# Output projection by tiles, MLP by halves inside the tile loop, and the weights' product with 1/sum on VectorE

## The diff under test

Five things move. The output projection of tile n - 3 is done at the end of slot n in PSUM bank 4, from a ring of two tiles that stands in `ff`, and VectorE adds it to y tile by tile. Shift, layer norm and MLP run by halves of 512 tokens: the first half's layer norm and its first unit stand in slots 8 and 9, the rest behind the loop, with the units ordered by half instead of by chunk. The token shift for the next layer is done by halves as each half of y is complete. The weights of q, k and v are loaded one layer ahead, and those of the output projection by themselves. The product of the weights with 1/sum goes from GpSimd to VectorE, directly behind the reciprocal.

```diff
@@ -188,10 +188,10 @@
...
 p_att = big[:, 0:NT * T].rearrange("p (k t) -> p k t", k=NT)
-ln_t = as_t(big)
-ln_c = big[:, T:2 * T]
+ln_t, ln_c = as_t(rot[:, 0, :]), rot[:, 1, :]
 gelus = big[:, 2 * T:2 * T + 3 * HALF].rearrange("p (i n) -> p i n", i=3)
 ff = sb("ff", [P, PAIRS, T])
+o_ring = ff[:, PAIRS - 1, :].rearrange("p (i h n) -> p i h n", i=2, h=PAIRS)
 v_win = sb("v_win", [P, NT, HEADS, DH])
...
@@ -329,6 +334,11 @@
...
+    def load_qkv(l):
+        sp.dma_start(layer_w[:, 0:INNER], layer_d[l][:, 0:INNER]).then_inc(lw_loaded.sem, 16)
+        sp.dma_start(layer_w[:, INNER:2 * INNER], layer_d[l][:, 2 * INNER:3 * INNER]).then_inc(lw_loaded.sem, 16)
+        sp.dma_start(layer_w[:, 2 * INNER:3 * INNER], layer_d[l][:, WQK_COLS:WQK_COLS + INNER]).then_inc(lw_loaded.sem, 16)
...
@@ -336,20 +346,22 @@
...
             sp.wait_ge(wo_ps.sem, wo_ps.at(li, 0))
...
+            sp.dma_start(layer_w[:, 3 * INNER:], layer_d[l][:, WQK_COLS + INNER:]).then_inc(lw_loaded.sem, 16)
             for i in range(NT):
...
                     sp.dma_start(v_shift[0:DH, shift_slot(i + 1), :, :], v_win[DH:P, i, :, :]).then_inc(v_moved[i % 3].sem, 16)
+                if i == 0:
+                    sp.wait_ge(y_done.sem, y_done.at(li, 0))
+                    sp.dma_start(mlp_w[:, :], mlp_d[l]).then_inc(mlp_loaded.sem, 16)
+            if more or l + 1 < LAYERS:
+                load_qkv((l + 1) % LAYERS)
         sp.wait_ge(out_done.sem, out_done.at(b, 1))
...
     sp.dma_start(x_in[:, :, :], tokens(x_d, 0)).then_inc(x_loaded.sem, 16)
+    load_qkv(0)
     with sp.Fori(0, B - 1) as b:
...
@@ -558,17 +570,16 @@
...
         w2 = mlp_w[:, 2 * HID:].rearrange("p (j d) -> p j d", j=len(CHUNKS))
-        pe.wait_ge(lw_loaded.sem, lw_loaded.at(li, 48))
+        pe.wait_ge(lw_loaded.sem, lw_loaded.at(li, 64))
         if l == 0:
             pe.wait_ge(ao_sb.sem, ao_sb.at(b, 1))
-        pe.wait_ge(y_done.sem, y_done.at(li, 0))
-        pe.wait_ge(shifted.sem, shifted.at(li, 1))
-        pe.wait_ge(copied.sem, copied.at(li, 1))
...
             cols = h_s[:, i * P:(i + 1) * P]
+            if i % 4 == 0:
+                pe.wait_ge(shifted.sem, shifted.at(li, i // 4 + 1))
+                pe.wait_ge(copied.sem, copied.at(li, i // 4 + 1))
             if i:
...
@@ -621,11 +632,62 @@
...
+        def project_out(i):
+            pe.wait_ge(o_sb.sem, o_sb.at(li, i + 1))
+            pe.wait_ge(s_sub.sem, s_sub.at(li, min(i + 3, NT)))
+            if i:
+                pe.wait_ge(y_tile.sem, y_tile.at(li, i))
+            for hp in range(PAIRS):
+                last = mm(ps[:, 4, 0:P], wo[:, hp, :], o_ring[:, i % 2, hp, :], start=(hp == 0), stop=(hp == PAIRS - 1))
+            last.then_inc(wo_ps.sem, 1)
+        def turn_half(c, bank):
+            pe.wait_ge(shifted2.sem, shifted2.at(li, c + 1))
+            pe.wait_ge(copied2.sem, copied2.at(li, c + 1))
+            for t in range(4):
+                last = nc.tensor.transpose(ps[:, bank, t * P:(t + 1) * P], h_s[:, (4 * c + t) * P:(4 * c + t + 1) * P], ident)
+            last.then_inc(lnl_tp.sem, 1)
+        def turn_back(c, bank):
+            pe.wait_ge(lnl_t.sem, lnl_t.at(li, c + 1))
+            for t in range(4):
+                last = nc.tensor.transpose(ps[:, bank, t * P:(t + 1) * P], ln_t[:, 4 * c + t, :], ident)
+            last.then_inc(lnl_ps.sem, 1)
+        def up(u):
+            c, j, (lo, n), banks = unit(u)
+            if j == 0:
+                pe.wait_ge(lnl_c.sem, lnl_c.at(li, c + 1))
+            if u >= 2:
+                pe.wait_ge(up_sb.sem, up_sb.at(li, u - 1))
+            for bank, o in zip(banks, (lo, HID + lo)):
+                last = mm(ps[0:n, bank, :], w1[:, o:o + n], ln_c[:, c * HALF:(c + 1) * HALF], start=True, stop=True)
+            last.then_inc(up_ps.sem, 1)
+        def down(c, bank):
+            pe.wait_ge(up_sb.sem, up_sb.at(li, 3 * c + 3))
+            for j, (lo, n) in enumerate(CHUNKS):
+                last = mm(ps[:, bank, :], w2[0:n, j, :], ff[0:n, j, c * HALF:(c + 1) * HALF],
+                          start=(j == 0), stop=(j == len(CHUNKS) - 1))
+            last.then_inc(down_ps.sem, 1)
...
                 project(n)
+            if n == NT:
+                pe.wait_ge(rotated.sem, rotated.at(li, NT))
+                turn_half(0, 0)
+            if n == NT + 1:
+                turn_back(0, 1)
             if 1 <= n <= NT:
                 turn_qk(n - 1)
+                if n == 1:
+                    pe.wait_ge(y_done.sem, y_done.at(li, 0))
                 if n >= 2:
...
@@ -636,8 +698,13 @@
...
                 pe.wait_ge(qk_sb.sem, qk_sb.at(li, 2 * n))
+                if n >= 4:
+                    pe.wait_ge(y_tile.sem, y_tile.at(li, n - 3))
                 mask_bank(n - 1, 4)
                 scores(n - 1)
+            if n == NT + 1:
+                pe.wait_ge(mlp_loaded.sem, mlp_loaded.at(li, 16))
+                up(0)
             next(aside, None)
...
@@ -883,16 +932,18 @@
...
             act.wait_ge(sim_ps.sem, sim_ps.at(b, n + 1))
-            fn(p_att[:, kt, c * HALF:(c + 1) * HALF], ps[:, (n + 2) % 4, :], ACT.Exp, scale=D ** -0.5).then_inc(sim_exp.sem, 1)
-    def shift(li, b):
+            fn(p_att[:, kt, c * HALF:(c + 1) * HALF], ps[:, n % 4, :], ACT.Exp, scale=D ** -0.5).then_inc(sim_exp.sem, 1)
+    def shift(c, signal):
+        lo = c * HALF + (c == 0)
+        fn(h_s[64:P, lo:(c + 1) * HALF], y[64:P, lo - 1:(c + 1) * HALF - 1], ACT.Copy).then_inc(signal.sem, 1)
+    def middle_part(b, aside):
         act.wait_ge(y_in.sem, y_in.at(b, 1))
-        act.wait_ge(y_done.sem, y_done.at(li, 0))
-        fn(h_s[64:P, 1:T], y[64:P, 0:T - 1], ACT.Copy).then_inc(shifted.sem, 1)
-    def middle_part(b, aside):
-        shift(b * LAYERS, b)
+        act.wait_ge(y_done.sem, y_done.at(b * LAYERS, 0))
+        for c in range(2):
+            shift(c, shifted)
         for m in range(NT):
...
@@ -934,12 +985,35 @@
...
             act.wait_ge(o_ps.sem, o_ps.at(li, i + 1))
-            fn(ff[:, :, i * P:(i + 1) * P], ps[:, 2, :].rearrange("p (h n) -> p h n", h=PAIRS), ACT.Copy).then_inc(o_sb.sem, 1)
+            if i >= 2:
+                act.wait_ge(wo_ps.sem, wo_ps.at(li, i - 1))
+            fn(o_ring[:, i % 2, :, :], ps[:, 2, :].rearrange("p (h n) -> p h n", h=PAIRS), ACT.Copy).then_inc(o_sb.sem, 1)
...
+        def take_norm(c, bank):
+            act.wait_ge(lnl_ps.sem, lnl_ps.at(li, c + 1))
+            fn(ln_c[:, c * HALF:(c + 1) * HALF], ps[:, bank, :], ACT.Identity, bias=lv(l, "ln_b"), scale=lv(l, "ln_g")).then_inc(lnl_c.sem, 1)
+        def gelu(u):
+            c, j, (lo, n), banks = unit(u)
+            act.wait_ge(up_ps.sem, up_ps.at(li, u + 1))
+            if u >= 3:
+                act.wait_ge(up_sb.sem, up_sb.at(li, u - 2))
+            fn(gelus[0:n, u % 3, :], ps[0:n, banks[1], :], ACT.Gelu, bias=lv(l, f"b1g{j}", n)).then_inc(gelu_sb.sem, 1)
+        def shift_mid(c):
+            act.wait_ge(y_tile.sem, y_tile.at(li, 4 * c + 4))
+            if c == 0:
+                act.wait_ge(v_ps2.sem, v_ps2.at(li, NT))
+            shift(c, shifted2)
+        def shift_next(c):
+            act.wait_ge(y_done.sem, y_done.at(li, c + 1))
+            shift(c, shifted)
...
@@ -950,40 +1024,49 @@
...
                 norms(n)
+            if n == NT:
+                rsqrt_of(1, li, lnl_mv, lnl_log, lnl_rstd, 0, 4, 1)
+            if n == NT + 1:
+                take_norm(0, 1)
             next(aside, None)
...
             next(aside, None)
+            if n == NT + 1:
+                gelu(0)
             if n >= 2:
...
             next(aside, None)
...
+            if n == NT - 1:
+                shift_mid(0)
+        next(aside, None)
+        shift_mid(1)
+        next(aside, None)
+        gelu(1)
+        gelu(2)
+        next(aside, None)
+        rsqrt_of(1, li, lnl_mv, lnl_log, lnl_rstd, 4, 8, 2)
+        next(aside, None)
+        take_norm(1, 3)
+        next(aside, None)
+        gelu(3)
+        next(aside, None)
+        if l + 1 < LAYERS:
+            shift_next(0)
+        gelu(4)
+        next(aside, None)
+        gelu(5)
+        for _ in range(3):
+            next(aside, None)
+        if l + 1 < LAYERS:
+            shift_next(1)
...
         for l in range(LAYERS):
...
             layer_part(b * LAYERS + l, l, aside)
...
@@ -1276,8 +1359,14 @@
...
+    def copy(c, signal):
+        half = slice(c * HALF, (c + 1) * HALF)
+        nc.vector.tensor_copy(h_s[0:64, half], y[0:64, half]).then_inc(signal.sem, 1)
     def layer_part(li, l, aside):
-        nc.vector.tensor_copy(h_s[0:64, :], y[0:64, :]).then_inc(copied.sem, 1)
+        if l == 0:
+            for c in range(2):
+                copy(c, copied)
         nc.vector.memset(k_rot[:, :, 0:WIN], 0.0)
...
@@ -1316,48 +1405,92 @@
...
             nc.vector.reciprocal(rden[:, i % 2, :], den[:, i % 2, :]).then_inc(p_den.sem, 1)
+            dve.wait_ge(p_den.sem, p_den.at(li, i + 1))
+            p = by_row(p_win[:, i % 2, :])
```

(164 more changed lines are left out.)

## The program it belongs to

```python
h = shift_token(x)                      # half of the channels moved by one token
q, k, v = split(h @ wqkv)
q, k = rotary_xpos(l2norm(q) * qs, l2norm(k) * ksc)
sim = masked(q * 8 @ k.T)               # each window and the one before it
attn = softmax(sim)
x = x + (attn @ v) @ wo
h = layer_norm(shift_token(x)) * lg + lb
a, g = split(h @ w1 + b1)
x = x + (a * gelu(g)) @ w2 + b2
```

## Baseline

| what | before |
|---|---|
| median of 3 runs | 3186.68 us (3179.69 to 3191.78) |
| the profiled execution's own time | 3190.27 us |
| its span | 3188.5 us |
| mean granted TensorE clock | 0.885 of full speed |
| PE busy | 2448.1 us (77%) |
| DVE busy | 1965.3 us (62%) |
| ACT busy | 1705.1 us (53%) |
| POOL busy | 868.0 us (27%) |

### Profiler output for the unedited kernel

The page is one execution under the profiler, slowest core; times in us unless marked ns, Lnnn a source line. Parts: engine busy times, 40 slices in busy tenths (PEclk is TensorE's granted clock), DMA queues, the critical chain, the costliest instruction groups (busy, mean ns, idle before and its releaser), DMA issues.

```text
span 3188.5 us, 42784 instructions
## 1 busy us (share of the span) xinstructions
PE 2448.1 (77%) x15888; PEld 1375.5 (43%) x15888; DVE 1965.3 (62%) x3331; ACT 1705.1 (53%) x2880; POOL 868.0 (27%) x452
## 2 busy tenths in 40 slices
PE   4588687877888778876888768788687887878786
PEld 2254344543535435443444434444344443445443
DVE  5546585576746767466673676736677466763564
ACT  4446465564656645465454755547455374653452
POOL 0114051231503315032240424204152040511441
PEclk9799798997999889998899988898888998889898
DMA  1000000100010010100001001010010100101110
GB/s 60 11 27 16 24 21 2 48 13 27 19 33 18 10 31 16 34 17 22 21 13 34 21 19 24 9 38 21 15 28 6 41 19 21 24 2 37 29 28 12
DMA packets 47157, 72.59 MB, mean 23 GB/s; under 512 B 6224, under 2 KB 22992, under 8 KB 46672
## 3 DMA queue, kind: packets, MB, share of 16 engines
q1 hardware_dynamic: 46928, 69.57, 8.3%
HBM read 33.90 MB, written 4.19 MB: 12 GB/s over the span
## 4 chain that ended last, share of the span: by engine, by line
PE 30%; issue 29%; DVE 17%; POOL 12%; ACT 12%; SPq 0%; POOLq 0%; DMA 0%; ACTq 0%; DVEq 0%
PE ps L535 6%; POOL work L1419 4%; POOL work L1415 4%; PE ps L547 3%; POOL work L1423 3%; PE ps L678 2%; PE ps L387 2%; DVE den L1316 2%; ACT L734 2%; ACT work L734 2%; PE ps L619 2%; ACT big L734 2%; PE ps L684 2%; PE ps L609 1%; DVE ssq L1301 1%
## 5 line engine op out<-in xcount | busy, mean ns | idle before, releaser
L734 ACT ACTIVATE big<-ps 128x512 f32<-128x512 f32 x896 | 492.5, 596 | 483.1 <-PE ps L609 171.3
L1419 POOL TENSOR_TENSOR work<-work,big 128x1024 f32<-128x1024 f32 x128 | 303.9, 2374 | 1558.9 <-DVE big L1296 1558.9
L1415 POOL TENSOR_TENSOR work<-work,rden 128x1024 f32<-128x1024 f32 x128 | 251.9, 1968 | 587.3 <-DVE rden L1318 587.3
L1316 DVE TENSOR_REDUCE den<-work 128x8 f32<-128x1024 f32 x128 | 155.6, 1216 | 274.7 <-ACT work L734 274.7
L1301 DVE TENSOR_REDUCE ssq<-big 128x16 f32<-128x1024 f32 x128 | 154.1, 1204 | 162.8 <-ACT big L734 162.8
L1423 POOL TENSOR_TENSOR work<-work,rn 128x1024 f32<-128x1024 f32 x128 | 249.2, 1947 | 10.0
L609 PE MATMUL ps<-const,work 128*128 128x128 f32 x1024 | 153.7, 296 | 85.1 <-POOL work L1415 84.9
L678 PE MATMUL ps<-big,mlp_w 128*128 128x512 f32 (+1 forms) x384 | 201.8, 670 | 10.5 <-DVE ff L1353 10.2
L619 PE MATMUL ps<-big,v_shift 128*64 128x64 f32 x2048 | 164.2, 238 | 45.7 <-ACT big L734 45.7
L619 PEld LDWEIGHTS ps<-big,v_shift 128*64 128x64 f32 x2048 | 148.0, 151 | 113.7 <-issue 112.9
L585 PE MATMUL ps<-const,work 128*128 128x128 f32 x1024 | 148.4, 293 | 56.1 <-POOL work L1423 56.1
(11 more groups left out here) (216 smaller groups left out, 5228.0 us busy)
## 6 DMA issues: line engine op xcount, KB each, us to landing
v_shift<-v_win SPq DMA_DIRECT2D x240, 128.0 KB, 2.3
mlp_w<-in_mlps SPq DMA_DIRECT2D x16, 533.0 KB, 4.5
layer_w<-in_layers SPq DMA_DIRECT2D x32, 256.0 KB, 3.5
layer_w<-in_layers SPq DMA_DIRECT2D x16, 512.0 KB, 5.3
x_in<-in_x SPq DMA_DIRECT2D x8, 512.0 KB, 4.7
out<-work SPq DMA_DIRECT2D x8, 512.0 KB, 3.7
big<-in_table SPq DMA_DIRECT2D x1, 2048.0 KB, 9.8
front_w<-in_front SPq DMA_DIRECT2D x1, 1408.0 KB, 5.7
```

The costliest lines, as they stand in the source:

```text
L734: return nc.scalar.activation(out, in_, func, **more)
L1316: nc.vector.tensor_reduce(den[:, i % 2, :], by_row(p_win[:, i % 2, :]), axis=AX, op=ALU.add).then_inc(p_sum.sem, 1)
L1415: add(p, p, each(rden[:, i % 2, :], P), ALU.mult).then_inc(p_norm.sem, 1)
L1419: add(rot[:, i % 2, :], rot[:, i % 2, :], rot_sin, ALU.add).then_inc(rot_sum.sem, 1)
```

## Forecast, written ahead of the run

Bound by handovers between engines, not one engine: 14 loaded layers gaining 2 to 4 us each (about 45 us) and two unloaded ones 10 each (20 us) take 3186.7 to 3123 us, range 3050 to 3192 us.

## Measured

Slower: a run takes 1.3% more time than it did.

The changed kernel takes 3225.66 us (median of 4 runs, 3225.09 to 3227.37), the kernel before 3186.1 us. The ratio is 1.0126, with a 95% interval of 1.0106 to 1.0145: about 39.6 us, or 1.3%, slower. The profiled execution's own time is 3226.03 us, its span 3224.2 us, the mean granted TensorE clock 0.880 of full speed (0.885 before).

A forecast was written before the change was run, and what follows sets the result against it.

The forecast's parts named there:

- the reordered layer: Tail behind the last loop: 24 us instead of 43, 18 or 19 less in last layers, 15 to 17 where shared.
- The product costs 1.3 us for each tile of a loaded loop, and half of that in an unloaded one: Tile loop, VectorE, between reciprocal and sum of squares: 10 us for the 8 tiles of a loaded loop, half in others.
- 15 to 17 us less in a tail that other work shares: Tail behind a loaded layer's loop: shortened by 15 to 17 us, against 18 or 19 in the last layers.
- 4 us for the last slots: Last two slots of the loop: they take on half a layer norm and the first gelu, about 4 us.
- Three quarters of the projection moves into the loop: Head of the tail: three quarters or more of the 10.13 us output projection moves into the loop.
- Two more table loads per layer, mostly hidden: Each layer: two more table loads of 1.28 us, expected to be mostly hidden.
- The strongest way to the other side: Whole kernel: product 166 us, tables 41, tails giving back only 160; about 3234 us; slower had chance 0.11.

## Review

### Why the prediction was wrong

The forecast was 3123 us, and the kernel took 3225.66. Its sum had two large terms: the product on VectorE as a cost, and the reordered layer as a gain of more. The first was priced too high, 150 us where 98 were measured. The second was 198 us (14 layers at 12, two at 15) where 56 were measured, and that decided the sign. (The sum also has a slip: 15 to 17 less 10 and 4 is 1 to 3 us per loaded layer and not 2 to 4, which gives about 3139 us.) A loaded layer here is one of the 14 that share the engines with work for the next batch entry; the last entry's two layers have none of it.

**Main cause.** The product of the softmax weights with 1/sum, moved from GpSimd to VectorE, sits in front of the sum of squares on the chain of the loops and costs more than the rest of the change saves. With the product alone put back on GpSimd the changed kernel took 3127.64 us (98 us less); with it alone moved in the kernel before, 3298.78 us (115 us more). All the rest of the change, output projection by tiles, MLP and token shift by halves, and earlier weight loads, is then worth only 56 us. No run took these parts from each other.

**"The product costs 1.3 us for each tile of a loaded loop, and half of that in an unloaded one": right place, size too high.** This made 150 us in all; the two runs measured 98 and 115. Inside the change it was 0.87 us for a loaded tile and 0.17 us for an unloaded one. Where the chain runs through it, a tile does pay it: in the third interval between rotations of a loaded first layer, 12.17 us became 13.45. But part of it falls into waits: in the second layer's loop it costs 3.5 us for seven intervals.

**A second price that the forecast did not have: the clock.** In the next interval of the same loop TensorE waits longer for the other engines, and the granted clock of what follows is lower. Transposes and products of one interval, TensorE's timeline in the kernel before:

```profile
1795.61 0.40 PE L435 MATMUL ps<-v_c,front_w 128*32 128x256 f32 x1 [1.65 <-ACT v_c L734]
...
1796.16 1.09 PE L609 MATMUL ps<-const,work 128*128 128x128 f32 x8
1797.19 0.40 PE L435 MATMUL ps<-v_c,front_w 128*32 128x256 f32 x1
```

The same ones after:

```profile
1831.20 0.40 PE L447 MATMUL ps<-v_c,front_w 128*32 128x256 f32 x1 [2.92 <-ACT v_c L783]
...
1831.76 1.75 PE L620 MATMUL ps<-const,work 128*128 128x128 f32 x8
1833.44 0.63 PE L447 MATMUL ps<-v_c,front_w 128*32 128x256 f32 x1
```

TensorE has waited 2.92 us instead of 1.65 for ScalarE ahead of this stretch, and the eight transposes take 1.75 us instead of 1.09, the later small products 0.63 instead of 0.40. The interval lasts 15.09 instead of 12.61 us, 2.5 us more for a product of 1.2 us, and has a mean granted clock of 0.89 where it had 1.00, between the levels of 2.4 and 1.2 GHz (first row before, second after: window, its length, busy us of PE, PEld, DVE, ACT and POOL, granted clock, DMA share, GB/s):

```profile
1795.15:1807.76 12.61, 10.85 (x104) 6.46 (x104) 7.13 (x8) 10.43 (x19) 6.16 (x3) 1.00 0.10 22
...
1830.74:1845.83 15.09, 13.14 (x112) 8.31 (x112) 8.67 (x10) 10.56 (x19) 4.26 (x2) 0.89 0.08 18
```

With the product put back on GpSimd this interval is again 12.61 us at 1.00, and with the product alone moved in the kernel before it is 15.08 us at 0.88. Over the whole first loop of this batch entry TensorE's busy time is 80.1 us with the product on VectorE and 75.1 without, for the same work; in the second layer's loop there is no such difference (80.6 and 80.5). The Trainium skill, TensorE: Matmul & The Clock Gate, section "HAM oscillation — how this bites in real kernels", tells of a loop that falls back to the lower clock in every tile because of its waits; the trace agrees, with waits on other engines in the place of DMA. No run took the clock apart from the wait, so the share of each is read off, not shown.

**"15 to 17 us less in a tail that other work shares": the step that failed.** The forecast took the tail of the last layers, 19 us shorter, and cut it by a few us for the others, and with 4 us for the last slots came to 12 us gained for each loaded layer, 168 us in all. With the product left on GpSimd the stretches behind the loops, last slots included, were 9.1 us shorter in a loaded first layer and 3.2 us in a second, against 12 forecast for each: 82 us too much over the seven pairs (an estimate from these means). In the last entry, where nothing shares the layer, they were 15.8 us shorter each, against 15 forecast. Taking the next entry's work out of the layers in both kernels shows that the sharing makes the difference: the change then gained 188.8 us, product included, and the stretch behind a first layer's loop was 19.4 us shorter instead of 7.1.

The trace shows what becomes of the gain in a second layer's tail. In the kernel before, the whole output projection (L651) ran while VectorE did the next entry's range reductions, the work ahead of its sines (L1239, L1242), and was ready before VectorE came to its addition (L1334). VectorE:

```profile
2044.66 2.00 DVE L1239 TENSOR_SCALAR z_c<-z_c 128x512 f32<-128x512 f32 x1
...
2057.00 2.14 DVE L1242 SCALAR_TENSOR_TENSOR v_c<-z_c,v_c 128x512 f32<-128x512 f32 x3
...
2059.51 0.68 DVE L1334 TENSOR_TENSOR y<-y,ps 128x512 f32<-128x512 f32 x1
```

TensorE:

```profile
2050.43 7.03 PE L651 MATMUL ps<-ff,layer_w 128*128 128x512 f32 x16
2061.93 1.97 PE L372 MATMUL ps<-const,h_s 128*128 128x128 f32 x8 [4.47 <-ACT h_s L734]
2068.32 1.11 PE L665 MATMUL ps<-const,big 128*128 128x128 f32 x4 [4.43 <-DVE big L1345]
```

Taking 7 us of projection out of this tail takes nothing off its path. With the halves, and the product put back on GpSimd, part of the same reductions (L1322, L1325) stands ahead of the addition of tile 6 (L1412, the first row of the two), and tile 7 can be projected only behind that. VectorE:

```profile
2024.18 2.00 DVE L1322 TENSOR_SCALAR z_c<-z_c 128x512 f32<-128x512 f32 x1
...
2033.74 2.14 DVE L1325 SCALAR_TENSOR_TENSOR v_c<-z_c,v_c 128x512 f32<-128x512 f32 x3
...
2036.26 0.28 DVE L1412 TENSOR_TENSOR y<-y,ps 128x128 f32<-128x128 f32 x1
2038.77 0.29 DVE L1412 TENSOR_TENSOR y<-y,ps 128x128 f32<-128x128 f32 x1 [2.23 <-PE ps L642]
```

TensorE:

```profile
2030.00 1.06 PE L642 MATMUL ps<-ff,layer_w 128*128 128x128 f32 x8
2036.69 2.05 PE L642 MATMUL ps<-ff,layer_w 128*128 128x128 f32 x8 [5.63 <-DVE y L1412]
...
2051.65 1.11 PE L657 MATMUL ps<-const,work 128*128 128x128 f32 x4 [7.10 <-DVE work L1147]
```

It waits 5.63 us for the addition, so that the last addition to y ends 34.5 us behind the last rotation, where it was 33.6 us in the kernel before. It then waits 7.10 us for the normalised second half (L1147), because ScalarE does sines, cosines and table loads for the next entry ahead of the logarithm (log_a). ScalarE, its statistics ready at 2045.65:

```profile
2045.81 1.28 ACT L783 ACT_TABLE_LOAD   x1
...
2048.36 1.28 ACT L778 ACT_TABLE_LOAD   x1
2049.66 0.30 ACT L783 ACTIVATE log_a<-mean_var,const 128x4 f32<-128x4 f32 x1
```

As this tail reads, more and shorter steps pass VectorE and ScalarE more often, and each passage queues behind the foreign work that stands there in order. No run moved this work within the tail, so the runs show that sharing takes the gain, and the trace how in this tail.

**"Three quarters of the projection moves into the loop": true, but at a price that the forecast put at nothing.** Eight products, 1.13 us, join each round (one tile) of TensorE, and in the kernel before TensorE had little to spare there: of the two rounds that take turns there without other work, it waited 0.65 us for the rotation, ahead of its transposes, in the longer one (9.26 us) and nothing in the shorter (8.49 us), and in each 0.83 us for the copied weights, a wait that stays. With the product put back on GpSimd a round grew from 8.87 us on average to 9.55, in which TensorE waits only 0.83 and 0.30 us, and with the product on VectorE to 10.03 us. All but the product made the two loops 2.5 and 4.1 us longer in a loaded pair and 3.3 and 3.6 us in the last one, 53 us over all layers (an estimate from these means). That it is the projection is read from TensorE's rounds; no run left it out of the loop. The waits of the projection for the scores' bank matter less: with the addition to y moved behind the product the kernel took 3199.04 us, 27 us less, and with the product back on GpSimd that move changed nothing (3130.36 against 3127.64 us).

**"Two more table loads per layer, mostly hidden".** 25 more were executed, not 32, for 32.0 us of ScalarE. The Trainium skill, ScalarE: Activation LUTs, section "What ACT_TABLE_LOAD costs", states about 1283 ns for the load itself; the trace agrees, with a mean of 1283 ns. The drain of about 1380 ns that the section adds to each switch doesn't show here: in the rows above, the load of 2045.81 ends at 2047.09, and ScalarE's next operation starts at 2047.11. No run isolated their price.

**The strongest way to the other side**, 3234 us, came near the measured time by luck, with other terms: it took 166 us for the product and 41 us for the tables against 160 us from the tails. Measured were 98 us for the product against 56 for all the rest.

### What to carry to other kernels

A chain that is shortened in a stage with foreign work queued on the same engines gives back only what that work leaves: measure the gain in the loaded stage, not in the clean last iteration, which here gained 12 us per layer against 3. An operation moved from an engine that works beside the chain to one that stands in it is paid for in every round, here with 0.87 us for each loaded tile, even though it is faster there (1.29 against 1.97 us) and the engine was only 62% busy. Where rounds or entries of one trace differ, as here by 3 us, compare means and not single ones. And before work is moved from a tail into a loop, count the round of the engine that gets it: with at most 0.65 us free in a round, 1.13 us more did not fit.

### What the runs showed of the hardware that was not expected

TensorE's granted clock moved with small changes in its waits: in one interval of the loop, 1.3 us more of waiting ahead of a burst went with a mean clock of 0.89 instead of 1.00, and the same eight transposes took 1.75 instead of 1.09 us. There a product of 1.2 us on VectorE cost 2.5 us. In the interval before it the clock stayed at 1.00, and the same product cost 1.3 us.
